# Attention-only half steps reordered in a fused transformer kernel

**Profile.** The page is one execution under the profiler, slowest core; times in us unless marked ns, Lnnn a source line. Parts: engine busy times, 40 slices in busy tenths (PEclk is TensorE's granted clock), DMA queues, the critical chain, the costliest instruction groups (busy, mean ns, idle before and its releaser), DMA issues. The chain is left out here.

```text
span 901.7 us, 21911 instructions
## 1 busy us (share of the span) xinstructions
PE 829.4 (92%) x9131; PEld 626.7 (69%) x9131; DVE 702.8 (78%) x867; ACT 504.3 (56%) x713; POOL 440.7 (49%) x301
## 2 busy tenths in 40 slices
PE   4799999999999977776999999999999998999996
PEld 3566666667666635555788788787888886778784
DVE  6688796887978994897788888888888865575566
ACT  4455354453455425755777668766777466375351
POOL 5362332332323632567677776787767657341100
PEclk9999999999999989989999999999999999999998
DMA  9443434343433336000000000000000000886581
GB/s 286 129 120 100 131 100 142 95 119 117 122 120 126 106 96 210 16 15 13 3 13 14 14 13 2 15 15 13 11 5 14 14 13 2 178 184 170 148 187 71
DMA packets 59791, 73.51 MB, mean 82 GB/s; under 512 B 20720, under 2 KB 45296, under 8 KB 59120
## 3 DMA queue, kind: packets, MB, share of 16 engines
q1 hardware_dynamic: 59696, 72.15, 29.6%
HBM read 46.57 MB, written 21.36 MB: 75 GB/s over the span
## 5 line engine op out<-in xcount | busy, mean ns | idle before, releaser
L425 PE MATMUL bank<-norm_hi,ff_hi 128*128 128x512 f32 x256 | 108.6, 424 | 5.2 <-ACT f_g L1053 3.2
L924 ACT ACTIVATE g<-bank 128x512 f32<-128x512 f32 x64 | 38.3, 599 | 129.7 <-PE bank L427 129.7
L426 PE MATMUL bank<-norm_lo,ff_hi 128*128 128x512 f32 x256 | 100.1, 391 | 0.0
L427 PE MATMUL bank<-norm_hi,ff_lo 128*128 128x512 f32 x256 | 100.1, 391 | 0.0
L809 POOL TENSOR_TENSOR pT_lo<-pr,pT_hi 128x1024 bf16<-128x1024 f32 x32 | 79.8, 2497 | 28.2 <-ACT pT_hi L1036 28.2
L427 PE MATMUL bank<-norm_hi,k_lo 128*128 128x512 f32 (+1 forms) x256 | 86.7, 339 | 0.0
L1533 DVE TENSOR_TENSOR f_lo<-f_h,f_hi 128x512 fp32r<-128x512 f32 x64 | 73.3, 1146 | 13.8 <-ACT f_hi L1060 13.8
L1281 DVE TENSOR_TENSOR h<-bank,g 128x512 f32<-128x512 f32 x64 | 44.0, 687 | 51.2 <-PE bank L427 50.6
L1528 DVE TENSOR_TENSOR f_h<-bank,f_g 128x512 f32<-128x512 f32 x64 | 43.8, 684 | 29.8 <-PE bank L427 25.0
L425 PE MATMUL bank<-norm_hi,k_hi 128*128 128x512 f32 x128 | 61.5, 480 | 4.8 <-DVE up_lo L437 2.4
L425 PEld LDWEIGHTS bank<-norm_hi,ff_hi 128*128 128x128 f32 x256 | 48.2, 188 | 21.7 <-issue 7.4
(11 more groups left out here) (254 smaller groups left out, 2560.5 us busy)
## 6 DMA issues: line engine op xcount, KB each, us to landing
raw_a<-in_genW SPq DMA_DIRECT2D x64, 256.0 KB
generated<-raw_b SPq DMA_DIRECT2D x32, 512.0 KB, 3.1
wd<-generated SPq DMA_DIRECT2D x16, 512.0 KB, 5.8
wu<-generated SPq DMA_DIRECT2D x16, 512.0 KB, 7.0
x<-in_xT SPq DMA_DIRECT2D x8, 512.0 KB, 13.6
vB<-vT SPq DMA_DIRECT2D x64, 64.0 KB
out_T<-o SPq DMA_DIRECT2D x16, 256.0 KB, 6.7
raw_a<-in_upT SPq DMA_DIRECT2D x4, 512.0 KB, 8.4
```

Of the source, the lines that this page charges most:

```text
L425: nc.tensor.matmul(out_, w_hi, hi, start=start, stop=False)
L426: nc.tensor.matmul(out_, w_hi, lo, start=False, stop=False)
L427: return nc.tensor.matmul(out_, w_lo, hi, start=False, stop=stop)
L924: nc.scalar.activation(g[:, m % 2], bank[2 * (m % 2)][:], ACT.Gelu).then_inc(g_ready, 1)
```

**Timings so far.**

| what | before |
|---|---|
| time, median of 3 runs | 906.99 us (904.02 to 907.74) |
| the profiled execution: its own time | 903.26 us |
| its span in the trace | 901.7 us |
| TensorE (PE) matmul busy | 829.4 us, 92% |
| VectorE (DVE) busy | 702.8 us, 78% |
| ScalarE (ACT) busy | 504.3 us, 56% |
| GpSimd (POOL) busy | 440.7 us, 49% |

**Task.**

```python
def _rmsnorm(x):
    return x * jax.lax.rsqrt(jnp.mean(x * x, axis=-1, keepdims=True) + EPS)
...
def _ada_rmsnorm(x, t, gamma_w, beta_w):
    gamma = (t @ gamma_w.T)[:, None, :]
    beta = (t @ beta_w.T)[:, None, :]
    return gamma * _rmsnorm(x) + beta
...
a_alpha = (t @ attn_alpha_w.T)[:, None, :]
x = x + a_alpha * _attention(_ada_rmsnorm(x, t, attn_gamma_w, attn_beta_w), W_q, W_k, W_v, W_o)
f_alpha = (t @ ffn_alpha_w.T)[:, None, :]
return x + f_alpha * _swiglu(_ada_rmsnorm(x, t, ffn_gamma_w, ffn_beta_w), gate_w, hidden_w, out_w, out_b)
```

**Modification.** The four half steps of `fill` get another order on each engine. On TensorE the output products of half steps 0 and 1 are made one half step later, ahead of `weigh`; two of three `keep_warm` calls are gone; `mean` of chain 0 comes one half step sooner, and `mean` of chain 1 follows the v projection of half step 3. In half step 4 `weigh(3)`, `spread_max(4)` and `turned_scores(4)` stand ahead of the first `gate_value`. On VectorE the maxima of the next half step stand between the two calls of `normalize`, and the splits of the feed-forward weights, `norm_scale` and `leave` move. GpSimd and ScalarE follow. Waits are set anew to match. In the diff, longer runs of removed lines, all of them in the four `fill` functions shown above, are cut to "..."; empty lines are left out.

```diff
@@
 def schedule_a(fill, engine_iter, close):
     for u in range(FF_LAG):
-        fill(u, chain_of_unit.get(u), chain_of_unit.get(u + 1))
+        fill(u)
     for u in range(FF_LAG, UNITS + FF_LAG):
         engine_iter(u, u < UNITS, u + 1 < UNITS, 0 < u <= UNITS, chain_of_unit.get(u), chain_of_unit.get(u + 1), ff_part(u), last_part(u))
     close()
@@
             pool.wait_ge(n_norm, j * 2 + 1)
             nc.gpsimd.tensor_tensor(n4, n4, over_tokens(cv[:, beta, :, span(c, CB)]), ALU.add).then_inc(n_norm, 1)
-        def fill(u, j, j_next):
+        def fill(u):
+            if u == 0:
+                norm_sum(0)
+                rest(0, 0)
+                rest(0, 1)
+                newton(0)
+            if u == 1:
+                scale_shift(0)
+                rest(1, 0)
+                rest(1, 1)
+            if u == 2:
+                o_part(0)
+                add_attention(0)
+                rest(2, 0)
+                rest(2, 1)
             if u == 3:
-                newton(j)
-                scale_shift(j)
-                o_part(2)
-                norm_sum(j_next)
+                o_part(1)
+                add_attention(1)
+                norm_sum(1)
                 rest(3, 0)
                 rest(3, 1)
+                newton(1)
+                o_part(2)
+                scale_shift(1)
                 add_attention(2)
...
+                norm_sum(2)
         def it(u, now, ahead, before, j, j_next, ff, last):
@@
                 act.wait_ge(out_in, 16)
                 split_weights(act, None, raw_b[:], (out_hi,), (out_lo,), (0, 512, 1024, 1536), fh_ready, fl_ready)
-        def fill(u, j, j_next):
+        def fill(u):
             if u > 0:
                 turned_max(u)
             q_part(u + 1)
...
+            if u == 0:
+                square(0)
+            if u >= 2:
+                o_part(u - 2)
             if u > 0:
                 exps(u, 0)
                 exps(u, 1)
             k_part(u + 1)
-            if j is not None:
-                read(j)
-                root(j)
+            if u == 3:
+                square(1)
             weights(u, 0)
             weights(u, 1)
-            if u > 0:
-                o_part(u - 1)
-            if u == 2:
+            if u == 0:
+                read(0)
+                root(0)
+            if u == 1:
                 norm_high(0)
             v_part(u + 1)
-            if u > 0:
+            if u in (1, 2):
                 split_feed_forward(u)
-            if u == 2:
+            if u == 3:
+                read(1)
+                root(1)
+                o_part(2)
                 split_feed_forward(3)
-            if j_next is not None:
-                square(j_next)
+                square(2)
+                norm_high(1)
         def relu(c):
@@
             if last and last[0] == 0:
                 widen(0)
-            if j is not None:
+            if u == FF_LAG:
+                turned_max(u)
+                exps(u, 0)
+                exps(u, 1)
+            elif j is not None:
                 read(j)
             if last:
                 take_rows(last[0])
@@
                 silu(c, m)
             if last:
                 relu(last[0])
+            if u == FF_LAG:
+                read(j)
             if j is not None:
                 root(j)
-            if now:
+            if now and u > FF_LAG:
                 turned_max(u)
             if ff:
                 high(c, m)
                 silu(c, m + 1)
-            if now:
+            if now and u > FF_LAG:
                 exps(u, 0)
                 exps(u, 1)
             if last:
@@
             else:
                 split_weights(None, dve, raw_b[:], (out_hi,), (out_lo,), (0, 512, 1024, 1536), fh_ready, fl_ready, 8)
-        def fill(u, j, j_next):
+        def fill(u):
             q_part(u + 1)
+            if u == 1:
+                norm_scale(0)
+            if u >= 2:
+                split_feed_forward(u - 1)
             if u == 3:
...
+                leave(1)
             k_part(u + 1)
+            if u == 2:
+                leave(0)
             if u > 0:
                 normalize(u - 1, 0)
-                normalize(u - 1, 1)
             maxima(u + 1, 0)
             maxima(u + 1, 1)
             split_max(u + 1)
+            if u > 0:
+                normalize(u - 1, 1)
             v_part(u + 1)
-            if u == 2:
+            if u == 1:
                 norm_low(0)
-            if u > 0:
-                leave(u - 1)
-                split_feed_forward(u)
-            if j is not None:
-                norm_scale(j)
+            if u == 3:
+                split_feed_forward(3)
+                norm_scale(1)
+                leave(2)
+                norm_low(1)
         def statistics(c):
@@
                 maxima(u, 0)
                 maxima(u, 1)
                 split_max(u)
+            if u == FF_LAG:
+                normalize(u - 1, 0)
+                normalize(u - 1, 1)
             if ff:
                 c, m = ff[0], ff[1] * 4
                 gated_ff(c, m)
-            if before:
+            if before and u > FF_LAG:
                 normalize(u - 1, 0)
             if ff:
                 low(c, m)
@@
                 if last[0] > 0:
                     finish_last(last[0] - 1)
                 statistics(last[0])
-            if before and u < UNITS:
+            if before and FF_LAG < u < UNITS:
                 normalize(u - 1, 1)
             if ff:
                 gated_ff(c, m + 1)
@@
                     pe.wait_ge(n_lo, chain_index("a", v // 2) + 1)
             if v > FF_LAG:
                 pe.wait_ge(o_norm, v * 2 - 3)
-            elif v > 2:
-                pe.wait_ge(ysca_ready, v - 2)
+                if v == FF_LAG + 1:
+                    pe.wait_ge(n_root, chain_of_unit[FF_LAG] * 3 + 1)
+            elif v == 4:
+                pe.wait_ge(ysca_ready, 1)
+            elif v == 3:
+                pe.wait_ge(q_lo, 3)
             elif v == 2:
-                pe.wait_ge(q_lo, 2)
+                pe.wait_ge(n_root, 1)
             elif v == 1:
                 pe.wait_ge(gen_act, GSTEPS)
             project_feature(v, 0, r0)
@@
                 pe.wait_ge(ysca_ready, u)
                 if u + 1 < UNITS:
                     pe.wait_ge(q_lo, u + 2)
-                if u + 1 in chain_of_unit:
+                if u + 1 > FF_LAG and u + 1 in chain_of_unit:
                     pe.wait_ge(n_root, chain_of_unit[u + 1] * 3 + 1)
             elif u + 1 < UNITS:
                 pe.wait_ge(v_lo, u + 2)
@@
         def output(u):
-            if u + 2 < UNITS:
+            if u < 2:
+                pe.wait_ge(q_lo, u + 4)
+            elif u + 2 < UNITS:
                 pe.wait_ge(q_lo, u + 3)
-            if u < FF_LAG - 1 and u + 1 in chain_of_unit:
-                pe.wait_ge(n_root, chain_of_unit[u + 1] * 3 + 1)
-            if u < FF_LAG - 1:
+            if u == 2:
+                pe.wait_ge(n_root, 4)
                 keep_warm(r0, 10)
             pe.wait_ge(ol_ready, u + 1)
             for t in range(HALVES):
@@
         def mean(j, u):
             pe.wait_ge(n_sum, j + 1)
-            if u < FF_LAG:
-                pe.wait_ge(q_lo, u + 2)
+            if u == 0:
+                pe.wait_ge(q_lo, 2)
+            elif u == 3:
+                pe.wait_ge(ysca_ready, 2)
+            elif u == FF_LAG:
+                pe.wait_ge(o_norm, u * 2 - 1)
             else:
                 pe.wait_ge(ysca_ready, min(u - 1, UNITS))
             nc.tensor.matmul(r0[:], mean1[:], n_y0[:], start=True, stop=True).then_inc(n_ms, 1)
@@
                     if i == 3:
                         mm.then_inc(f_out, 1)
-        def fill(u, j, j_next):
+        def fill(u):
             if u > 0:
                 spread_max(u)
             project_q(u + 1)
             if u > 0:
                 turned_scores(u)
-            if u == 3:
-                mean(j, u)
             project_k(u + 1)
+            if u == 0:
+                mean(0, 0)
+            if u >= 2:
+                output(u - 2)
             if u > 0:
                 weigh(u - 1, 0)
                 weigh(u - 1, 1)
-            if j is not None and u < 3:
-                mean(j, u)
             scores(u + 1)
             project_v(u + 1)
-            if u > 0:
-                output(u - 1)
+            if u == 3:
+                mean(1, 3)
+                output(2)
         def down_last(c):
@@
                 mean(j, u)
             if last:
                 down_last(last[0])
+            if u == FF_LAG:
+                weigh(u - 1, 0)
+                weigh(u - 1, 1)
+                spread_max(u)
+                turned_scores(u)
             if ff:
                 c, m = ff[0], ff[1] * 4
                 gate_value(c, m)
             if u == FF_LAG:
                 mean(j, u)
-            if before:
+            if before and u > FF_LAG:
                 weigh(u - 1, 0)
                 weigh(u - 1, 1)
```

(47 more changed lines are left out.)

**Forecast.** It took half steps 1 to 3 and half step 4's opening as bounded by cross-engine chains, no engine full. Gate 2 us sooner, plus 4.5 for moved work, less 1.5, made 5 us saved: 902.5 us, range 897.5 to 907.5.

**Effect.** The kernel now needs 0.72% less time.

| what | before | after |
|---|---|---|
| time, median | 905.95 us (904.02 to 907.74, 5 runs) | 900.25 us (897.64 to 900.69, 5 runs) |
| ratio to before, 95% interval | | 0.9928 (0.9903 to 0.9953) |
| the profiled execution: its own time | 903.26 us | 900.25 us |
| its span in the trace | 901.7 us | 898.7 us |
| PE matmul busy | 829.4 us | 825.4 us |

The kernel became faster by 0.72%, about 6 us. The two `keep_warm` calls that are gone, of 10 products each (2.33 us for one call before), can account for PE's 4 us less.

The account below looks back on a forecast made before the run.

Parts of the forecast that it names:

- Half steps 1 and 2 shorter by about 8 us: Half step 2's maxima about 5 us sooner, its split about 4 us, gaining another 3; half step 3 near 387, not 395.15.
- Chain 1's mean no sooner: In half step 3, chain 1's mean waits for the v projection: near 401 us, where it was before (400.74).
- From mean to gate 17 to 18 us: Chain 1's mean to first gate product: 17 to 18 us instead of 19.6; gate near 418.5, 2 us sooner.
- 4.5 us for work moved into the gate's wait: Weigh, spread maxima and turned scores, formerly behind the gate, are done in its idle wait: about 4.5 us saved.
- 1.5 us for the lower clock and the later silu: Some 1.5 us lost to lower clock after idle time without warming products, and to the silu behind the exponentials.
- The form forecast for the slower side: Later mean bounds gate; contention keeps half step 3 near 392; gate near 424; clock adds 3 us: about 909 us.

**Why the prediction was right, and where it was not.**

The prediction was 902.5 us, from a sum of 5 us saved (from the 906.99 us known then, 5 us would give 902.0); measured were 900.25 us against 905.95, a ratio of 0.9928 (0.9903 to 0.9953). In the two traces 4.97 us are saved between the first projection of half step 0, from which times are counted here, and the first output product of the feed-forward block. The direction and the sum held, but the parts did not: the first gate product (the first product of the feed-forward block, for which the normalization called chain 1 prepares the input) came 0.4 us sooner where 2 were forecast, and the part behind it gave 4.6 where 3 were forecast.

- **Cause of the measured outcome.** Weigh of half step 3, the spread maxima and the turned scores of half step 4 are now made while chain 1 is still on its way to the gate, and ScalarE's exponentials of half step 4 move forward with them. The gate itself starts at 75.07 us instead of 75.48, but from the gate to the first feed-forward output product it is 20.15 us instead of 24.71. With the order of half step 4 put back on all engines, and all else as changed, that output product is at 100.14 us, against 100.19 in the kernel before, and the time is the old one (ratio 1.0008, 0.9987 to 1.003).
- **It needs the other half of the change.** The new order of half step 4 alone, in the kernel before, made it 0.6% slower: GpSimd wrote the low part of the softmax weights of half step 3 only behind chain 1's normalization, weigh waited 4.70 us for it, and the gate started 9.1 us later. With half steps 1 to 3 changed, GpSimd has it at 58.23 us instead of 79.52, ahead of the Newton steps.
- **Half steps 1 and 2 shorter by about 8 us: right in the sum.** Half step 3 starts at 41.70 us instead of 50.25, 8.55 sooner. Half step 1 gave 3.6 us where 5 were forecast (4.4 to 4.9 in three other kernels with the same half steps 1 to 3), half step 2 gave 5.0 where 3 were. VectorE's split of feed-forward weights in it took 2.98 us instead of 6.58, where 4 was forecast. With the maxima of the next half step put back behind both normalizations on VectorE, half step 3 starts 3.28 us later, and the first feed-forward output product 3.1 us later.
- **Chain 1's mean no sooner** (forecast near 401 us in the trace's own time): it is at 401.07, but this trace enters the changed part 2.05 us later. Counted from the first projection the mean came 1.72 us sooner, and 2.7 to 3.1 in the three other kernels with the same order. Most of the 8.55 us is given back here: the mean waits until attention of half step 1 is added to x, and the output product for it now stands behind the q and k projections and the turned scores of half step 3, at 47.41 instead of 48.64.
- **From mean to gate 17 to 18 us: the step that failed.** It took 20.95 us, more than the 19.64 before. Two things end close together there. Chain 1's last step, `norm_low`, ended 20.42 us behind the mean: the forecast left out VectorE's split of the output weights, which took 5.47 us, so that `norm_scale` began 2.75 us after the Newton steps had ended. With that split behind `norm_low`, the chain ended 18.46 us behind the mean. But the gate still came 20.19 us behind the mean, only 0.76 sooner than with the change as it is, since the forecast also took the work moved ahead of the gate as free. The turned scores end last: the gate starts 0.53 us behind `norm_low` in the changed kernel, and 1.73 us with the split moved, where 1.37 us of TensorE's idle time among the turned scores has no releaser in the profile and stays open. The kernel with the split moved was not measurably faster (ratio 0.9935 against 0.9928). The Trainium skill (SBUF — State Buffer, "Who interferes with whom") says that a VectorE instruction with two SBUF inputs contends with a GpSimd instruction that reads SBUF. The split is one, and the traces agree: 5.47 us with GpSimd at such work for 4.33 us of it, 3.55 us with 1.20 us of it.
- **4.5 us for work moved into the gate's wait, less 1.5 us for the lower clock and the later silu.** The traces show the two together: 4.56 us, not 3. On TensorE's list 3.9 us are taken out directly, 2.8 between the first two rows of gate products (weigh with its wait of 0.87) and 1.1 behind the second (turned scores). The first silu did not come later: it ended 3.96 us behind the gate's start instead of 6.56, since it no longer stands behind the next normalization's `read`, which needs a mean made behind the gate. No run parts this change of ScalarE's order from TensorE's. The gate's products ran at a granted clock of 1.00 in 2.9 us, before and after. The lower clock shows ahead of the gate: the output products of half step 2 were busy 2.93 us at 0.52, where they took 1.70 at 1.00 before. With 32 unused products ahead of them instead of 10 (and 10 more ahead of each half step's spread maxima, which made the kernel no faster) they ran at 1.00 in 1.69 us, and from mean to gate it was 20.11 us.
- **The clock counts in another way too.** With half step 4 put back, the gate followed 5.66 us of idle time and ran at 0.51, 5.16 us for products that took 2.90. The lead of 2.31 us that the gate had on the kernel before was spent there. The Trainium skill (TensorE: Matmul & The Clock Gate, "What's actually happening") states two levels, 1.2 GHz for an idle TensorE and 2.4 GHz for a busy one; this trace agrees, with 0.51 and 1.00 of full speed. A run with half step 4 put back that meant to keep the gate at full clock with more unused products didn't reach that, so what the clock spent is read from the trace and not shown by a run.

The sum was 2 + 4.5 - 1.5 = 5 us; the traces have 0.4 + 4.6 = 5.0. So the total is right by two errors of about 1.6 us that cancel, which is luck, and only the forecast of the moved work was near for its reason (4.5, and 3.9 seen on TensorE's list). How the 5 us divide is known only to about 1.5 us, as traces of the same half steps 1 to 3 differ by that at the mean. The form forecast for the slower side, chain 1's later mean making the gate the bound, did appear, but only far enough to keep the gate where it was.

**What to carry to other kernels.**

When early stages are made shorter, look for the first wait behind them that a cross-engine chain sets, and follow what that chain's own start depends on: here 8.55 us gained by half step 3 became 0.4 us at the gate. A wait that can't be shortened can still be filled. The filling work's last input must be made ready first, on whatever engine makes it: with that input late, the same filling cost 0.6%. Then ask when the filling work itself ends, since it can become the new bound once the chain is shortened, as it did with VectorE's split moved. And count the two ends of a saving from a point inside the same trace: of 1.74 us that the gate seemed to gain by that move, 0.98 were there before the edit could act.

**What the runs showed of the hardware.**

- Two kernels ran the same 32 unused products (7.07 us, granted clock 1.00) ahead of the output product of half step 2. In one it followed 2.84 us of idle time at the low clock (0.58 us for its first product), in the other 3.16 us of idle time at full clock (0.38 us). So the length of the last gap doesn't by itself tell the clock behind it.
- Executions differ by 2 to 3 us in parts with the same instructions: the first projection of half step 0 starts between 344.14 and 346.95 us in the eight traces, and from the first feed-forward output product to the end it is either 454.7 to 455.2 or 456.5 to 456.8 us. Inside the changed part, the mean of chain 1 starts between 52.70 and 54.12 us in four kernels with the same order up to there. A difference of 2 us between kernels is therefore seen better at milestones inside the changed part, and one of 1 us there only from the nearest shared milestone. The trace of before is of an execution 2.7 us under its median, that of after is at its median. The 4.97 us saved between milestones are 0.55%, within the interval of the timed ratio, 0.9903 to 0.9953.
